# The inverse norms of a pair on GpSimd: 64 roots per row by an integer seed and two correction steps, in place of two calls of the power

## The chip, the cores and the metric

The kernel runs on one core of one Trainium2 chip. The metric is the device time of one execution in microseconds. Engines are called as the profile calls them: PE (TensorE matmul), PEld (its weight loads), DVE (VectorE), ACT (ScalarE), POOL (GpSimd), SP (the queue that issues DMAs).

## The reference

The input x is 4 x 1024 x 128 in float32. First comes a causal attention with 16 heads of 8 and a layer norm. Then six layers follow, each with a local attention (16 heads of 64, windows of 32 that look at themselves and the window before) and a gated feed-forward part, and a closing layer norm. What the change touches is the normalisation of q and k in every one of the six layers:

```python
def l2norm(t):
    return t / jnp.maximum(jnp.linalg.norm(t, axis=-1, keepdims=True), 1e-12)
def attn_layer(x, Wqkv, qs, ksc, Wo):
    q, k, v = jnp.split(x @ Wqkv, 3, -1)     # 16 heads of 64 each
    q = l2norm(q) * qs
    k = l2norm(k) * ksc
    q = q * cos * scale + rotate_half(q) * sin * scale
    k = k * cos * inv + rotate_half(k) * sin * inv
    out = local_attention(q, k, v)
    return out @ Wo
```

So every token has 32 norms a layer: 16 of q and 16 of k.

## The kernel before, in words

`mla_attention` computes the first attention, `local_layers` the six layers, `closing_norm` the last norm. The change is in `local_layers` alone.

There the unit of work is a **pair**: 2 x 128 tokens (halves a = 0 and a = 1) of one batch in one layer. A sequence is four pairs (positions p = 0 to 3), a **round** is one sequence through one layer, and there are 6 x 4 = 24 rounds, so 96 pairs. The four positions of a round are written out in the body of a loop over rounds (`rounds`); the first round stands ahead of the loop. A **step** works on four pairs at once, one stage each: `now` is projected and rotated, `back1` (the pair of the step before) goes through the attention, `back2` through the output projection, `back3` through the feed-forward part; `new` is the next pair, whose first four chunks are already projected at the end of a step. No planner orders the work: each engine's `step` function is its order, and semaphores tie the engines together. An engine that waits holds back all that stands behind it in its own order.

The path of q and k through the engines, with the lines that matter:

- PE projects chunks of 512 columns into three PSUM banks used in turn (`bank_d`, L393). Chunks 0 to 3 are the q and k of half 0 and are made in the step before; chunks 4 to 7 are those of half 1. In the same ring of three banks also stand two banks of the feed-forward part and the two transposes `y` and `y2` (`ring_d`). A bank is filled again when DVE has freed the entry three places before (`fill_d`). At the end of a step the order is chunk 0, chunk 1, chunk 2, chunk 3, `y2`: so chunk 3 needs chunk 0 freed, and `y2` needs chunk 1 freed.
- ACT squares each chunk into `sq` (L606); DVE sums the squares per head into `ss` (L788, once for two chunks) and multiplies the chunk by a table of sines, cosines and scales into `products` (`rotate`, L790), which frees the bank. The rotation of the chunks 0 and 4 waits for `qk_ready` of the same half of the pair before, since `products` is read until then. The rotation of chunk 0 of a round's first pair also waits for `table_ready`.
- POOL adds the two parts of the products (`add_products`, L910, one instruction for each half), clamps the 32 sums of squares (L914), raises them to the power -0.5 (L915), and multiplies (`norm_qk`, L933), which signals `qk_ready`. PE then transposes q and k in the next step (L435): half 0 first, then, after chunk 4, half 1; the first transposes of a half wait for its `qk_ready`.
- Also on POOL: `normalise_x1` (L920 to L924) makes the normalised input `xn` of the feed-forward part of `back3`; its variance comes from DVE (L806), its transposes on PE (L484, `xn`) wait for it, and PE does nothing else until then. `normalise` (L940) scales the softmax of `back1` in two phases, after DVE's `inv_sum` (L770). `make_table` (L900, two instructions) builds the table of the next round in the step p = 3, after DVE has rotated chunk 7.

POOL's order in a step is: add_products(0), inverse_norms(0), normalise_x1, normalise(0), norm_qk(0), normalise(1), at p = 3 make_table, add_products(1), inverse_norms(1), norm_qk(1).

DVE's order is: statistics of `back3`, rotate chunks 4 and 5, shift of softmax phase 0, rotate chunk 6, sum of phase 0, shift of phase 1, rotate chunk 7, sum of phase 1, hidden units, add `y`, rotate chunks 0 to 3 of the new pair, add `y2`.

ACT's order after its copies of the transposed q and k: squares of chunks 4 to 7, exponentials of phase 0, copy of `xn`, exponentials of phase 1, copy of `yT`, the gates (L666), the copies of the transposed softmax, and so on.

`link` gives an instruction a semaphore increment and lets POOL wait for it at once, so that linked instructions follow one another only when each is done.

Of the kernel before, what the change touches and what calls it, by code (L numbers as in the profile page):

```python
# [16 lines left out]
i32 = mybir.dt.int32  # L17
ALU = mybir.AluOpType
ACT = mybir.ActivationFunctionType
AX = mybir.AxisListType  # L20

P = 128
# [4 lines left out]
DEPTH, HEADS, DH, WINDOW = 6, 16, 64, 32  # L27
# [10 lines left out]
RSQRT_MAGIC = 0x5F3759DF  # L38
FLT_MAX = 3.4028235e38
# [73 lines left out]
def local_layers(nc, x_dram, x1_dram, w):  # L113
# [5 lines left out]
    with ExitStack() as ctx:  # L119
        def sb(name, shape, dt=fp32):  # L120
            return ctx.enter_context(nc.sbuf_tensor(name, shape, dt))

        def sem(name):
            return ctx.enter_context(nc.semaphore(name))
# [18 lines left out]
        sq = [sb(f"sq{i}", [P, HEADS, DH]) for i in range(2)]  # L143
# [3 lines left out]
        ss = sb("ss", [P, 2, 2 * HEADS])  # L147
        rnorm = sb("rnorm", [P, 2, 2 * HEADS])
        clamped = sb("clamped", [P, 2, 2 * HEADS])
        minus_half = sb("minus_half", [P, 2 * HEADS])  # L150
        epsilon = sb("epsilon", [P, 2])
        var_eps = sb("var_eps", [P, 2])
        rstd = sb("rstd", [P, 2])
# [48 lines left out]
        a_filled, a_free = sem("a_filled"), sem("a_free")  # L202
        squared = sem("squared")
        var_ready = sem("var_ready")
        qk_ready = sem("qk_ready")
        table_ready = sem("table_ready")
        scores_ready, scores_used = sem("scores_ready"), sem("scores_used")
# [19 lines left out]
        def prev(s):  # L227

            return Step(s.f, s.p - 1) if s.p else Step(s.f - 1, POS - 1)

        def chunk_at(pair, i):

            s = pair.step
            if i < EARLY and pair.lag == 0:
                s = prev(s)
            return ring_d.at(s, chunks[i])
# [5 lines left out]
        def later(n, first=1):  # L242


            return not isinstance(n, int) or n >= first

        def runs(pair):


            return pair.exists  # L250
# [485 lines left out]
        def _(dve):  # L736
# [35 lines left out]
            def rotate(pair, i):  # L772


                if not runs(pair):
                    return
                a, kind, c = chunks[i]
                if i == 0 and pair.p == 0:
                    dve.wait_ge(table_ready, pair.f + 1)
                slot, n = chunk_at(pair, i)  # L780
                bank = bank_d[slot]
                t4 = table[:, 2 * pair.p + a, :, :, :]
                kq = "qk".index(kind)
                if i % 4 == 0 and (later(pair.n)):
                    dve.wait_ge(qk_ready, 2 * pair.n + a - 1)
                dve.wait_ge(squared, 8 * pair.n + i + 1)
                if c:
                    nc.vector.tensor_reduce(ss[:, a, HEADS * kq:HEADS * (kq + 1)], sq[i // 2 % 2][:, :, :], AX.X, ALU.add)  # L788
                head = HEADS * kq + 8 * c
                nc.vector.tensor_tensor(  # L790
                    products[:, a, head:head + 8, :, :].rearrange("p h r (o d) -> p h r o d", o=2),
                    bank[:, :].rearrange("p (h r d) -> p h r d", r=2, d=DH // 2).unsqueeze(3).to_broadcast([P, 8, 2, 2, DH // 2]),
                    t4[:, kq, :, :].rearrange("p (r o) d -> p r o d", o=2).unsqueeze(1).to_broadcast([P, 8, 2, 2, DH // 2]),
                    ALU.mult).then_inc(d_free, 1)
# [74 lines left out]
        def _(pool):  # L869
            links = [0]  # L870

            def link(ins):
                links[0] += 1
                ins.then_inc(p_link, 1)
                pool.wait_ge(p_link, links[0])
# [13 lines left out]
                                                 pattern=[[0, 16], [sign, WINDOW]], channel_multiplier=-sign))  # L889

            link(nc.gpsimd.memset(epsilon[:, :], 1e-5))
            link(nc.gpsimd.memset(minus_half[:, :], -0.5))
            for q in (0, 2):
                nc.gpsimd.memset(mask[32 * q:32 * q + 32, 1, :, 0, 0:WINDOW], MASKED).then_inc(constants_ready, 1)
# [14 lines left out]
            def add_products(s, a):  # L909
                link(nc.gpsimd.tensor_tensor(products[:, a, :, 0, :], products[:, a, :, 0, :], products[:, a, :, 1, :], ALU.add))  # L910

            def inverse_norms(a):

                link(nc.gpsimd.tensor_scalar(clamped[:, a, :], ss[:, a, :], FLT_MAX, 1e-24, ALU.min, ALU.max))  # L914
                link(nc.gpsimd.tensor_tensor(rnorm[:, a, :], clamped[:, a, :], minus_half[:, :], ALU.pow))  # L915

            def normalise_x1(pair):

                pool.wait_ge(var_ready, pair.n + 1)
                link(nc.gpsimd.tensor_tensor(var_eps[:, :], mean_var[:, :, 1], epsilon[:, :], ALU.add))  # L920
                nc.gpsimd.tensor_scalar(neg_mean[:, :], mean_var[:, :, 0], -1.0, 1.0, ALU.mult, ALU.mult)
                link(nc.gpsimd.tensor_tensor(rstd[:, :], var_eps[:, :], minus_half[:, 0:2], ALU.pow))
                for a in range(2):
                    last = nc.gpsimd.tensor_scalar(xn[:, a, :], xs1[pair.par][:, a, :], neg_mean[:, a:a + 1],  # L924
                                                   rstd[:, a:a + 1], ALU.add, ALU.mult)
                last.then_inc(xn_ready, 1)

            def norm_qk(s, a):

                back1 = s.pair(1)  # L930
                if runs(back1):
                    pool.wait_ge(a_filled, ring_a.at(s, f"qk{4 * a + 3}")[1] + 1)
                nc.gpsimd.tensor_tensor(qk_rot[:, a, :].rearrange("p (h d) -> p h d", d=DH),  # L933
                                        products[:, a, :, 0, :],
                                        rnorm[:, a, 0:2 * HEADS].unsqueeze(2).to_broadcast([P, 2 * HEADS, DH]),
                                        ALU.mult).then_inc(qk_ready, 1)
# [7 lines left out]
            def step(s):  # L944
                now, back1, back3 = s.pair(0), s.pair(1), s.pair(3)
                if runs(now):
                    pool.wait_ge(d_free, chunk_at(now, 3)[1] + 1)
                    add_products(s, 0)
                    inverse_norms(0)
                if runs(back3):  # L950
                    normalise_x1(back3)
                if runs(back1):
                    normalise(back1, 0)
                if runs(now):
                    norm_qk(s, 0)
                if runs(back1):
                    normalise(back1, 1)
                if runs(now):
                    pool.wait_ge(d_free, chunk_at(now, 7)[1] + 1)
                    if s.p == POS - 1:  # L960
                        make_table(s.f + 1)
                    add_products(s, 1)
                    inverse_norms(1)
                    norm_qk(s, 1)
                if s.p == POS - 1:
                    nc.gpsimd.sem_clear(p_link)
                    links[0] = 0

            rounds(pool, step)


# [769 lines left out]
```

## Time and profile before

| what | value |
|---|---|
| median of 3 runs | 5035.57 us (5034.55 to 5038.77) |
| the profiled execution's own time | 5033.9 us |
| its span in the trace | 5032.1 us |
| PE busy | 4258.0 us (85%) |
| POOL busy | 3317.2 us (66%) |
| DVE busy | 2925.1 us (58%) |
| ACT busy | 2870.9 us (57%) |
| the layers' stretch | about 930 to 4945 us of the span |

The page gives the busy time of each engine; a busy share is a mean over stages, and the first attention (the first 915 us) leaves POOL nearly idle. A line of a timeline gives start, duration, engine, source line, operation and tiles; in brackets stands the idle time of the engine before it, and what ended it. "issue" is idle time that no wait in the profile explains. Some instructions are drawn to overlap the next one a little: their spans are rounded up, and start-to-start distances are the safer reading.

### The profile page before, as it was taken

Reading aid. Unit: us, or ns where it says so; the run is one execution under the profiler, and the core shown is the slowest. Engines: PE = TensorE matmul, PEld = TensorE weight load, DVE = VectorE, ACT = ScalarE, POOL = GpSimd, SP = SyncE. Lnnn points to the kernel's source line nnn. Section 1 sums busy time; section 2 is a strip of 40 time slices with the busy share of each in tenths; the row PEclk is TensorE's granted clock in tenths of the full one; section 3 lists DMA queues with packets and bytes.
Section 4 is the critical chain, followed back from the end, with each engine's and each line's share of the span. In section 5 each row is a group of like instructions: output and inputs, shape, how many; then the busy total and the mean of one; then the engine's idle time right before and its main releaser. Section 6 shows DMA issues by size and latency. Waiting matters only on the chain. (4 is left out here: it accounts for less than half of the span.)

```text
span 5032.1 us, 165624 instructions
## 1 busy us (share of the span) xinstructions
PE 4258.0 (85%) x68354; PEld 2963.6 (59%) x68806; DVE 2925.1 (58%) x4217; ACT 2870.9 (57%) x4801; POOL 3317.2 (66%) x1514
## 2 busy tenths in 40 slices
PE   5878878688888888888888888888888888888884
PEld 2434444366666666666666666666666666666663
DVE  6565665565655565556555655565556555655564
ACT  2534445356665666666656666666666566655662
POOL 0000000588788888888788888888888888888882
PEclk9988989799999999999999999999999999999997
DMA  0000000222222222222222212222222122212222
GB/s 26 3 14 15 3 15 2 59 55 65 60 53 61 65 60 53 61 65 60 53 61 65 60 53 61 65 60 53 61 65 60 53 61 65 60 53 61 65 60 76
DMA packets 284570, 259.23 MB, mean 52 GB/s; under 512 B 122871, under 2 KB 258508, under 8 KB 271148
## 3 DMA queue, kind: packets, MB, share of 16 engines
q1 hardware_dynamic: 283820, 248.14, 18.3%
q8 instruction: 604, 9.90, 0.8%
q14 instruction: 146, 1.20, 0.1%
HBM read 117.63 MB, written 29.77 MB: 29 GB/s over the span
## 5 line engine op out<-in xcount | busy, mean ns | idle before, releaser
L790 DVE TENSOR_TENSOR products<-bank_d,table 128x1024 f32<-128x1024 f32 x772 | 937.6, 1215 | 787.5 <-ACT sq L606 751.9
L910 POOL TENSOR_TENSOR products<-products 128x2048 f32<-128x2048 f32 x192 | 870.5, 4534 | 373.7 <-DVE products L790 373.6
L915 POOL TENSOR_TENSOR rnorm<-clamped,minus_half 128x32 f32<-128x32 f32 x192 | 1044.1, 5438 | 16.0
L393 PE MATMUL bank_d<-w_qkv,xT 128*128 128x512 f32 x1544 | 832.0, 632 | 9.9 <-DVE products L790 8.5
L606 ACT ACTIVATE sq<-bank_d 128x512 f32<-128x512 f32 x772 | 467.8, 606 | 531.5 <-PE bank_d L393 521.6
L788 DVE TENSOR_REDUCE ss<-sq 128x16 f32<-128x1024 f32 x386 | 469.6, 1217 | 455.4 <-ACT sq L606 455.4
L933 POOL TENSOR_TENSOR qk_rot<-products,rnorm 128x2048 f32<-128x2048 f32 x192 | 695.4, 3622 | 14.9 <-POOL rnorm L915 14.0
L877 POOL MEMSET ident<- 128x128 f32 x1 | 0.2, 205 | 915.2 <-POOLq L1051 915.2
L462 PE MATMUL scores<-kT,qT 64*32 64x64 f32 x24576 | 424.2, 218 | 141.9 <-issue 79.5
L940 POOL TENSOR_TENSOR prob<-prob,inv_sum 128x1024 f32<-128x1024 f32 x192 | 365.0, 1901 | 261.8 <-DVE inv_sum L770 261.8
L435 PE MATMUL bank_a<-ident,qk_rot 128*128 128x128 f32 x3072 | 423.5, 293 | 116.5 <-issue 107.7
L435 PEld LDWEIGHTS bank_a<-ident,qk_rot 128*128 128x128 f32 x3072 | 376.7, 151 | 206.3 <-issue 154.4
L1478 DVE TENSOR_REDUCE part_max<-s_max 128x1 f32<-128x512 f32 (+3 forms) x768 | 398.1, 553 | 150.9 <-PE s_max L1227 105.6
L421 PE MATMUL bank_a<-v_back,probT 64*32 64x64 f32 x12288 | 429.4, 218 | 62.9 <-issue 62.9
L421 PEld LDWEIGHTS bank_a<-v_back,probT 64*32 64x32 f32 x12288 | 361.7, 107 | 158.0 <-issue 146.7
L421 PE MATMUL bank_a<-v,probT 64*32 64x64 f32 x12288 | 436.1, 218 | 11.3 <-issue 11.1
L1399 ACT ACTIVATE a_probT<-s_T 128x1024 f32<-128x1024 f32 x320 | 298.8, 938 | 247.4 <-PE s_T L1242 150.3
L393 PE MATMUL bank_a<-w_qkv,xT 128*128 128x512 f32 x768 | 402.3, 606 | 15.4 <-ACT gate L666 13.8
L462 PEld LDWEIGHTS scores<-kT,qT 64*32 64x32 f32 x24576 | 362.1, 107 | 88.9 <-issue 88.9
L653 ACT ACTIVATE attn<-bank_a 128x512 f32<-128x512 f32 x384 | 229.3, 597 | 271.1 <-PE bank_a L421 271.1
L421 PEld LDWEIGHTS bank_a<-v,probT 64*32 64x32 f32 x12288 | 362.9, 107 | 2.8 <-issue 1.3
L476 PE MATMUL bank_a<-attnT,w_o 128*128 128x256 f32 x1536 | 351.2, 382 | 0.0
(160 smaller groups left out, 7647.4 us busy)
## 6 DMA issues: line engine op xcount, KB each, us to landing
v_back<-v SPq DMA_DIRECT2D x96, 768.0 KB, 5.4
w_qkv<-in_Wqkv_dram SPq DMA_DIRECT2D x25, 1024.0 KB, 5.0
v_back<-v SPq DMA_DIRECT2D x192, 128.0 KB, 5.5
w_qkv<-in_Wqkv_dram SPq DMA_DIRECT2D x25, 512.0 KB, 5.2
xs<-x_layers SPq DMA_DIRECT2D x194, 64.0 KB, 2.0
w_o<-in_Wo_dram SPq DMA_DIRECT2D x24, 512.0 KB, 5.8
xr<-x_layers SPq DMA_DIRECT2D x96, 128.0 KB, 3.1
x<-x SPq DMA_DIRECT2D x96, 128.0 KB, 1.8
```

The costliest lines, as they stand in the source:

```text
L393: nc.tensor.matmul(bank[:, :], xT[:, P * a:P * (a + 1)], w_qkv[:, col:col + 512], start=True, stop=True).then_inc(d_filled if i < 8 else a ...
L421: last = nc.tensor.matmul(bank[32 * win:32 * win + 32, DH * (h - 8 * half):DH * (h - 8 * half + 1)], probT[ph][64 * u:64 * u + 64, hp, 32 ...
L435: last = nc.tensor.transpose(bank[:, P * j:P * (j + 1)], qk_rot[:, a, col:col + P], ident[:, :])
L462: last = nc.tensor.matmul(scores[row:row + 32, hp, u, :], qT[64 * h2:64 * h2 + 64, hp, 32 * win:32 * win + 32], kT[pair.par][64 * h2:64 * ...
L606: nc.scalar.activation(sq[j % 2][:, 8 * c:8 * c + 8, :], bank_d[slot][:, :].rearrange("p (h d) -> p h d", d=DH), ACT.Square).then_inc(squa ...
L788: nc.vector.tensor_reduce(ss[:, a, HEADS * kq:HEADS * (kq + 1)], sq[i // 2 % 2][:, :, :], AX.X, ALU.add)
L790: nc.vector.tensor_tensor(products[:, a, head:head + 8, :, :].rearrange("p h r (o d) -> p h r o d", o=2), bank[:, :].rearrange("p (h r d) ...
L910: link(nc.gpsimd.tensor_tensor(products[:, a, :, 0, :], products[:, a, :, 0, :], products[:, a, :, 1, :], ALU.add))
L915: link(nc.gpsimd.tensor_tensor(rnorm[:, a, :], clamped[:, a, :], minus_half[:, :], ALU.pow))
L933: nc.gpsimd.tensor_tensor(qk_rot[:, a, :].rearrange("p (h d) -> p h d", d=DH), products[:, a, :, 0, :], rnorm[:, a, 0:2 * HEADS].unsqueeze ...
L940: nc.gpsimd.tensor_tensor(prob[ph][:, :, :], prob[ph][:, :, :], inv_sum[:, ph, :].unsqueeze(2).to_broadcast([P, HEADS, 2 * WINDOW]), ALU.m ...
L1478: nc.vector.tensor_reduce(part_max[:, head, col:col + 1], s_max[m % 2][:, 0:width], AX.X, ALU.max).then_inc(max_free, 1)
```

## The change

The two calls of `inverse_norms` in a step (one per half, two instructions each) become one call for both halves (64 values a row, 13 instructions, all linked). In place of the power it takes a seed from the integer value of the float (`x * -0.5 + RSQRT_MAGIC` on the bits; the constant is 0x5F3759DF and was already in the file), then a cubic correction (six instructions) and a Newton step (four). As the sums of half 1 are needed as well, the call stands after `normalise(1)` and waits for a new semaphore, `ss_ready`, which DVE signals at its last sum of squares of the pair. `norm_qk(0)` moves behind it. The new order on POOL is: add_products(0), normalise_x1, normalise(0), normalise(1), inverse_norms of both halves, norm_qk(0), at p = 3 make_table, add_products(1), norm_qk(1).

```diff
--- before.py
+++ after.py
@@ -147,7 +147,10 @@
         ss = sb("ss", [P, 2, 2 * HEADS])
         rnorm = sb("rnorm", [P, 2, 2 * HEADS])
         clamped = sb("clamped", [P, 2, 2 * HEADS])
-        minus_half = sb("minus_half", [P, 2 * HEADS])
+        root_t = sb("root_t", [P, 2, 2 * HEADS])
+        root_u = sb("root_u", [P, 2, 2 * HEADS])
+        one = sb("one", [P, 1])
+        minus_half = sb("minus_half", [P, 2])
         epsilon = sb("epsilon", [P, 2])
         var_eps = sb("var_eps", [P, 2])
         rstd = sb("rstd", [P, 2])
@@ -202,6 +205,7 @@
         a_filled, a_free = sem("a_filled"), sem("a_free")
         squared = sem("squared")
         var_ready = sem("var_ready")
+        ss_ready = sem("ss_ready")
         qk_ready = sem("qk_ready")
         table_ready = sem("table_ready")
         scores_ready, scores_used = sem("scores_ready"), sem("scores_used")
@@ -785,7 +789,9 @@
                     dve.wait_ge(qk_ready, 2 * pair.n + a - 1)
                 dve.wait_ge(squared, 8 * pair.n + i + 1)
                 if c:
-                    nc.vector.tensor_reduce(ss[:, a, HEADS * kq:HEADS * (kq + 1)], sq[i // 2 % 2][:, :, :], AX.X, ALU.add)
+                    ins = nc.vector.tensor_reduce(ss[:, a, HEADS * kq:HEADS * (kq + 1)], sq[i // 2 % 2][:, :, :], AX.X, ALU.add)
+                    if i == 7:
+                        ins.then_inc(ss_ready, 1)
                 head = HEADS * kq + 8 * c
                 nc.vector.tensor_tensor(
                     products[:, a, head:head + 8, :, :].rearrange("p h r (o d) -> p h r o d", o=2),
@@ -889,6 +895,7 @@
                                                  pattern=[[0, 16], [sign, WINDOW]], channel_multiplier=-sign))
 
             link(nc.gpsimd.memset(epsilon[:, :], 1e-5))
+            link(nc.gpsimd.memset(one[:, :], 1.0))
             link(nc.gpsimd.memset(minus_half[:, :], -0.5))
             for q in (0, 2):
                 nc.gpsimd.memset(mask[32 * q:32 * q + 32, 1, :, 0, 0:WINDOW], MASKED).then_inc(constants_ready, 1)
@@ -909,17 +916,32 @@
             def add_products(s, a):
                 link(nc.gpsimd.tensor_tensor(products[:, a, :, 0, :], products[:, a, :, 0, :], products[:, a, :, 1, :], ALU.add))
 
-            def inverse_norms(a):
-
-                link(nc.gpsimd.tensor_scalar(clamped[:, a, :], ss[:, a, :], FLT_MAX, 1e-24, ALU.min, ALU.max))
-                link(nc.gpsimd.tensor_tensor(rnorm[:, a, :], clamped[:, a, :], minus_half[:, :], ALU.pow))
+            def inverse_norms():
+
+                r, x, t, u = (buf[:, :, :].rearrange("p a h -> p (a h)") for buf in (rnorm, clamped, root_t, root_u))
+                tt, ts = nc.gpsimd.tensor_tensor, nc.gpsimd.tensor_scalar
+                link(tt(x, ss[:, :, :].rearrange("p a h -> p (a h)"), one[:, 0:1].to_broadcast([P, 4 * HEADS]), ALU.mult))
+                link(ts(x, x, FLT_MAX, 1e-24, ALU.min, ALU.max))
+                link(ts(r.bitcast(i32), x.bitcast(i32), -0.5, float(RSQRT_MAGIC), ALU.mult, ALU.add))
+
+                link(tt(t, x, r, ALU.mult))
+                link(tt(t, t, r, ALU.mult))
+                link(ts(u, t, 0.375, -1.25, ALU.mult, ALU.add))
+                link(tt(u, u, t, ALU.mult))
+                link(ts(u, u, 1.0, 1.875, ALU.mult, ALU.add))
+                link(tt(r, r, u, ALU.mult))
+
+                link(tt(t, x, r, ALU.mult))
+                link(tt(t, t, r, ALU.mult))
+                link(ts(t, t, -0.5, 1.5, ALU.mult, ALU.add))
+                link(tt(r, r, t, ALU.mult))
 
             def normalise_x1(pair):
 
                 pool.wait_ge(var_ready, pair.n + 1)
                 link(nc.gpsimd.tensor_tensor(var_eps[:, :], mean_var[:, :, 1], epsilon[:, :], ALU.add))
                 nc.gpsimd.tensor_scalar(neg_mean[:, :], mean_var[:, :, 0], -1.0, 1.0, ALU.mult, ALU.mult)
-                link(nc.gpsimd.tensor_tensor(rstd[:, :], var_eps[:, :], minus_half[:, 0:2], ALU.pow))
+                link(nc.gpsimd.tensor_tensor(rstd[:, :], var_eps[:, :], minus_half[:, :], ALU.pow))
                 for a in range(2):
                     last = nc.gpsimd.tensor_scalar(xn[:, a, :], xs1[pair.par][:, a, :], neg_mean[:, a:a + 1],
                                                    rstd[:, a:a + 1], ALU.add, ALU.mult)
@@ -946,21 +968,19 @@
                 if runs(now):
                     pool.wait_ge(d_free, chunk_at(now, 3)[1] + 1)
                     add_products(s, 0)
-                    inverse_norms(0)
                 if runs(back3):
                     normalise_x1(back3)
                 if runs(back1):
                     normalise(back1, 0)
-                if runs(now):
-                    norm_qk(s, 0)
-                if runs(back1):
                     normalise(back1, 1)
                 if runs(now):
+                    pool.wait_ge(ss_ready, now.n + 1)
+                    inverse_norms()
+                    norm_qk(s, 0)
                     pool.wait_ge(d_free, chunk_at(now, 7)[1] + 1)
                     if s.p == POS - 1:
                         make_table(s.f + 1)
                     add_products(s, 1)
-                    inverse_norms(1)
                     norm_qk(s, 1)
                 if s.p == POS - 1:
                     nc.gpsimd.sem_clear(p_link)
```

## Rows read from the trace of the kernel before

**Rows 1.** The page, part 1: busy us and share of the span.

```profile
PE 4258.0 (85%) x68354; PEld 2963.6 (59%) x68806; DVE 2925.1 (58%) x4217; ACT 2870.9 (57%) x4801; POOL 3317.2 (66%) x1514
```

**Rows 2.** Windows: stretch, us, busy us by engine, clock, DMA share, GB/s.

```profile
1100.00:4900.00 3800.00, 3344.82 (x58772) 2444.00 (x59135) 2215.38 (x2638) 2336.31 (x4094) 3125.80 (x1410) 0.97 0.22 60
```

**Rows 3.** Waits in 2000:4000, which holds 48 steps: us, times, longest.

```profile
PE bank_a L484 <- POOL xn L924: 59.5, 36, 1.7
```

**Rows 4.** Groups of POOL by form in 2000:4000: busy us, mean ns.

```profile
L915 POOL TENSOR_TENSOR rnorm<-clamped,minus_half 128x32 f32<-128x32 f32 x96 | 522.0, 5438 | 8.0
L924 POOL TENSOR_SCALAR xn<-xs,neg_mean,rstd 128x128 f32<-128x128 f32 x96 | 42.3, 447 | 5.2
```

**Rows 5.** Timeline of POOL: step p = 1 (first line) and step p = 2.

```profile
2986.64 1.90 POOL L940 TENSOR_TENSOR prob<-prob,inv_sum 128x1024 f32<-128x1024 f32 x1 [0.61 <-DVE inv_sum L770]
...
3016.56 0.19 POOL L920 TENSOR_TENSOR var_eps<-mean_var,epsilon 128x2 f32<-128x2 f32 x1
3016.84 0.19 POOL L921 TENSOR_SCALAR neg_mean<-mean_var 128x2 f32<-128x2 f32 x1
...
3017.81 0.88 POOL L924 TENSOR_SCALAR xn<-xs,neg_mean,rstd 128x128 f32<-128x128 f32 x2
...
3025.12 1.90 POOL L940 TENSOR_TENSOR prob<-prob,inv_sum 128x1024 f32<-128x1024 f32 x1 [0.61 <-DVE inv_sum L770]
3026.98 4.53 POOL L910 TENSOR_TENSOR products<-products 128x2048 f32<-128x2048 f32 x1
3031.60 0.21 POOL L914 TENSOR_SCALAR clamped<-ss 128x32 f32<-128x32 f32 x1
3031.89 5.44 POOL L915 TENSOR_TENSOR rnorm<-clamped,minus_half 128x32 f32<-128x32 f32 x1
3037.49 3.62 POOL L933 TENSOR_TENSOR qk_rot<-products,rnorm 128x2048 f32<-128x2048 f32 x1 [0.16 <-POOL rnorm L915]
```

**Rows 6.** Timeline of PE, start of p = 2 to start of p = 3.

```profile
3005.71 2.00 PE L435 MATMUL bank_a<-ident,qk_rot 128*128 128x128 f32 x16
...
3018.82 0.43 PE L484 MATMUL bank_a<-ident,xn 128*128 128x128 f32 x2 [1.65 <-POOL xn L924]
...
3025.36 1.12 PE L393 MATMUL bank_a<-w_qkv,xT 128*128 128x512 f32 x2
...
3045.37 2.00 PE L435 MATMUL bank_a<-ident,qk_rot 128*128 128x128 f32 x16
```

**Rows 7.** Timeline of PE, end of p = 3 into p = 0.

```profile
3081.31 0.38 PE L484 MATMUL bank_d<-ident,y2T 128*128 128x128 f32 x2
3084.52 0.65 PE L435 MATMUL bank_a<-ident,qk_rot 128*128 128x128 f32 x4 [2.83 <-issue]
...
3111.56 1.13 PE L393 MATMUL bank_a<-w_qkv,xT 128*128 128x512 f32 x2 [0.63 <-ACT gate L666]
```

**Rows 8.** Timeline of ACT: exponentials of phase 1 at p = 2 and p = 0.

```profile
3021.40 1.06 ACT L642 ACTIVATE prob<-prob 128x1024 f32<-128x1024 f32 x1 [1.55 <-DVE prob L760]
...
3108.03 1.06 ACT L642 ACTIVATE prob<-prob 128x1024 f32<-128x1024 f32 x1 [3.33 <-DVE prob L760]
```

**Rows 9.** Timeline of POOL, step p = 3 into p = 0.

```profile
3064.86 1.90 POOL L940 TENSOR_TENSOR prob<-prob,inv_sum 128x1024 f32<-128x1024 f32 x1 [0.61 <-DVE inv_sum L770]
3066.72 4.68 POOL L900 TENSOR_TENSOR table<-rotary,qk_row 128x1024 f32<-128x1024 f32 x2
...
3081.87 3.62 POOL L933 TENSOR_TENSOR qk_rot<-products,rnorm 128x2048 f32<-128x2048 f32 x1 [0.16 <-POOL rnorm L915]
3085.45 4.51 POOL L910 TENSOR_TENSOR products<-products 128x2048 f32<-128x2048 f32 x1
```

**Rows 10.** Timeline of DVE, end of step p = 3.

```profile
3073.93 1.23 DVE L790 TENSOR_TENSOR products<-bank_d,table 128x1024 f32<-128x1024 f32 x1 [5.29 <-ACT sq L606]
3076.62 1.22 DVE L788 TENSOR_REDUCE ss<-sq 128x16 f32<-128x1024 f32 x1 [1.47 <-ACT sq L606]
3077.76 2.56 DVE L790 TENSOR_TENSOR products<-bank_d,table 128x1024 f32<-128x1024 f32 x2
```

## The prediction

> **What bounds the kernel now.** I began with the page's busy shares: PE 85%, POOL 66% [rows 1]. In the stretch of the layers POOL is busy 3126 of 3800 us, 82%, and PE 3345, 88% [rows 2]; so neither is plainly the bound, and single waits have to be read. Among the waits of 48 steps, PE waits 36 times for POOL's `xn`, 1.65 us each, 59.5 us in all [rows 3]: that is every step but p = 0. It is the one wait of PE that names POOL. Its cause is in POOL's order: `xn` stands behind the power of half 0, 5.44 us for 32 values [rows 4]. The timelines show the other places where POOL's end could matter: the transposes of half 1 at the start of the next step (PE, L435), and, at p = 3, the table for DVE.
>
> **What goes.** Per step two clamps and two powers go. From one clamp's start to `norm_qk` it is 0.29 + 5.60 = 5.89 us [rows 5], so 11.8 us of POOL's time a step.
>
> **What comes, X.** Thirteen linked instructions on 64 values: eight with two tensors, five with scalars. Start to start, a linked one takes 0.28 us on 2 values and 0.29 us on 32 [rows 5]. The part per value of a two-tensor instruction comes from the add of products: (4.53 - 0.19) us over 2046 values is 2.12 ns [rows 5], so 64 values add 0.13 us: 0.41 us each. For one tensor, 213 ns at 32 (the clamp [rows 5]) and 447 ns at 128 [rows 4] give at most 2.4 ns a value, so 0.29 to 0.37 us; I take 0.33. X = 8 x 0.41 + 5 x 0.33 = 4.9, with 0.08 us more for the longer gap that `norm_qk` shows before it (5.60 - 5.44 = 0.16 [rows 5]): **5.0 us**. Bounds: 13 x 0.28 = 3.6 us, if 64 values cost no more than 2; and 6.5 us, 0.5 each, since no row shows a multiply-add on integer views or 64 values (the nearest dear row is `xn`'s 447 ns on twice the values). I stay near the linked rows because ten of the thirteen are of their kind and size.
>
> The trace's distance from start to start is longer than its span (0.29 against 0.21 for the clamp [rows 5]), and I took the distance. The Trainium skill, "Perfetto Trace Analysis", section GPSIMD Engine Instruction, says that spans of this engine do not compose and that start-to-start spacing is to be used; the trace agrees. By spans alone X would be 8 x 0.32 + 5 x 0.25 = 3.8 us and the forecast below 5042.
>
> So POOL works about 6.8 us less a step. That alone is worth nothing; what counts is what each waiting engine sees.
>
> **Gain at `xn`.** `normalise_x1` now follows the add directly, 5.9 us earlier, and PE's 1.65 us wait goes [rows 3, 6]. What is late next? In step p = 0 PE does not wait for `xn`, so that step shows it: PE stands for ACT's gates before its next v chunk [rows 7]. From the start of the exponentials of phase 1 to that v chunk it is 3111.56 - 3108.03 = 3.53 us at p = 0 and 3025.36 - 3021.40 = 3.96 us at p = 2 [rows 6 to 8]. The exponentials wait for DVE in both, not for `xn`. So of 1.65 us only **0.43 us** a step is left, at p = 1, 2 and 3.
>
> **POOL's tail.** After `normalise(1)` starts, before: 1.86 to the add, 4.62 to the clamp, 0.29, 5.60 to `norm_qk(1)`, 3.62 for it: 15.99 us. After: 1.86, X = 5.0, 3.58 for `norm_qk(0)` (3081.87 to 3085.45 [rows 9]), 4.62 for the add, 3.62: **18.68 us**, because `norm_qk(0)` has moved behind, and one root call still stands there. `qk_ready` of half 1 comes 2.7 us later relative to the softmax sum. PE starts 0.13 us after the end of `xn` (3017.81 + 0.88 = 3018.69 against 3018.82 [rows 5, 6]); I use this for every signal to PE, and 0.08 for DVE, POOL's own distance between linked instructions (0.29 - 0.21 [rows 5]).
> - p = 1: the signal is at 2986.64 + 18.68 = 3005.32 [rows 5], PE can start at 3005.45. It started at 3005.71 [rows 6] and would at 3005.28 with the gain. So **0.26 us** of the 0.43 is left.
> - p = 2: 3025.12 + 18.68 + 0.13 = 3043.93 against 3045.37 - 0.43 = 3044.94 [rows 5, 6]: slack of 1.0 us, the full 0.43 is kept.
> - p = 0 has no gain at `xn`; its transposes stand further behind POOL, so it costs nothing up to X of about 8.
>
> **The table at p = 3.** This is the part that decides. `make_table` ran straight after `normalise(1)`, from 3066.72 [rows 9]. It now has the whole root call and `norm_qk(0)` ahead of it: 3064.86 + 1.86 + 5.0 + 3.58 + 4.68 = 3079.98. DVE's rotation of chunk 0 of the next round waits for it, at 3073.93 before [rows 10], now at 3080.06, 6.1 us late; behind it on DVE are chunks 1 to 3 and `y2`, and behind their banks PE. Before, DVE sat idle 5.29 us ahead of it and 1.47 us behind it [rows 10]. From row to row DVE takes 1.14 us, 1.22 for the last [rows 10]: chunk 1 is freed at 3080.06 + 1.14 + 1.14 + 1.22 = 3083.56. PE's `y2` uses the bank of chunk 1: 3083.69 in place of 3081.31 [rows 7], **2.38 us late**. The 0.43 us of this step is swallowed. PE's chunk 3 waits too, for chunk 0 (3081.28), but less. The idle 2.83 us of "issue" before the next round's first transposes [rows 7] come after `y2`, so I let them move along.
>
> At the other steps chunk 0 waits for `norm_qk(0)` instead, since it overwrites the products of half 0. By the rows of p = 3 that would be free at 3064.86 + 1.86 + 5.0 + 3.62 = 3075.34 [rows 9], 1.4 us after the start of before. Of the 6.1 us late at p = 3 only 2.4 reach PE, so 3.7 are hidden by the idle time of DVE and the order of the banks; 1.4 us are within that and cost nothing. If that cover is gone, they come back at `y2`. `ss_ready` costs nothing, as DVE's last sum of squares stands before its softmax sum of phase 1, for which POOL has waited anyway. The one memset more stands ahead of the loop and is nothing.
>
> **Sum.** A round: +2.38 (p = 3) - 0.43 (p = 2) - 0.26 (p = 1) = +1.69 us; 24 rounds: +41 us. On the profiled execution's 5033.9 us (span 5032.1, so 1.8 us lie around it) that is 5075. The profiled execution is 1.7 us below the median of the runs, which changes nothing here. **Forecast 5075 us, 0.8% slower.** X counts once in p = 3 and, above 4.8, in p = 1: at X = 3.6 the round is +0.1, at 5.5 about +2.7 (5099), at 6.2 about +4.1 (5132).
>
> **Rivals.**
> - *The loop's end hides the table.* PE idles 2.83 us between `y2` and the next transposes [rows 7]. If this is work that runs whatever `y2` does, up to 2.8 us of lateness vanish in it, and the gains stand: 24 x -0.69 = -17 us, or -27 with the 0.43 of p = 3: about 5012, faster. It decides if the gap shrinks as `y2` comes later. For it: the gap is just larger than my 2.38. Against: the loop's branch stands behind `y2` in PE's order. The Trainium skill, "Runtime: NRT & Kernel Launch", section Instruction fetch mechanics, says that a taken branch to a page not held must fetch it before going on; by that rule the gap starts when the branch is reached and moves with `y2`, which would give the forecast's 5075 and not 5012. No row shows the branch itself. Chance 0.12.
> - *The small instructions are dearer.* At X = 6.5 p = 3 costs 3.88, p = 1 gains nothing and loses 3006.95 - 3005.71 = 1.24, p = 2 0.06: +5.2 a round, 5158. The integer seed and 64 values are unseen; chance 0.15.
> - *They are as cheap as the floor*, X below about 4.0: +0.1 to +0.6 a round, within 0.2%: 5037 to 5048, chance 0.10.
> - *Nothing is gained at `xn`*, since another wait takes it all: 24 x 2.38, 5091, chance 0.08.
> - The forecast's own case: 0.55.
>
> **How the numbers follow.** A measurement of this kernel can tell about 0.2%, 10 us, from no change. The range 5035 to 5135 takes in the floor and X up to 6.2; it leaves out the first rival and the dear end of the second, about 0.2. Faster 0.12, within 0.2% 0.10, slower 0.78.
>
> **What would show it.** Right: the wait for `xn` is gone; PE waits for ACT's gates in all steps; at p = 3 DVE waits some 6 us longer for `make_table` and a wait on DVE's L790 stands ahead of PE's chunk 3 and `y2`; X between the start of the first new instruction and `norm_qk` is 4.6 to 5.5; POOL's busy time falls by some 650 us while the span grows. Wrong: `y2` late but the first transposes of p = 0 not; or an X far off 5; or a wait of PE for `qk_rot` at all steps.

## The result and the profile after

Changed kernel: median 5083.41 us of 4 runs (5079.79 to 5090.41); the kernel before beside it 5037.17 (5034.55 to 5042.20, 4 runs). The ratio is 1.0092, interval 1.0075 to 1.0110: 0.9% slower, 46 us. The forecast was 5075, 0.8% slower. The profiled execution has a span of 5084.7 us against 5032.1.

The page, part 1, of the changed kernel (compare [rows 1]):

```profile
PE 4409.0 (87%) x68806; PEld 2961.2 (58%) x68806; DVE 2908.9 (57%) x4217; ACT 2866.6 (56%) x4801; POOL 2591.8 (51%) x2379
```

POOL works 725 us less and the kernel is 53 us longer. Next the waits in 2000:4000, which holds 47 steps of this kernel and 48 of the one before [rows 3] (engine line <- what it waited for: us, times, longest):

```profile
DVE products L796 <- POOL qk_rot L955: 244.8, 35, 7.0
...
DVE products L796 <- POOL table L907: 142.0, 12, 11.8
...
PEld bank_a L397 <- ACT gate L670: 48.4, 47, 1.0
...
PE bank_a L397 <- ACT gate L670: 29.5, 47, 0.6
PEld bank_d L488 <- DVE products L796: 24.2, 15, 2.0
...
PE bank_d L488 <- DVE products L796: 13.6, 12, 1.1
...
PE bank_d L397 <- DVE products L796: 11.5, 12, 1.4
```

The same two waits for ACT's gates in the kernel before:

```profile
PEld bank_a L393 <- ACT gate L666: 27.6, 48, 1.0
...
PE bank_a L393 <- ACT gate L666: 7.5, 12, 0.6
```

PE's wait for `xn` is gone. PE's matmuls waited for ACT's gates in 12 of the 48 steps before, those of p = 0, and now do in all 47. And there is a new pair: DVE waits for `make_table` 11.8 us, 12 times (once a round), and PE waits for DVE ahead of chunk 3 and ahead of `y2`, also 12 times. The other wait of DVE, for `qk_rot`, stands in the 35 steps that are not p = 3, up to 7.0 us, and brings no wait of PE's matmuls there.

POOL's timeline at p = 3, against [rows 9]:

```profile
3085.24 1.90 POOL L962 TENSOR_TENSOR prob<-prob,inv_sum 128x1024 f32<-128x1024 f32 x1 [4.19 <-DVE inv_sum L774]
3087.10 0.29 POOL L923 TENSOR_TENSOR clamped<-ss,one 128x64 f32<-128x64 f32 x1
3087.48 0.24 POOL L924 TENSOR_SCALAR clamped<-clamped 128x64 f32<-128x64 f32 x1
3087.81 0.24 POOL L925 TENSOR_SCALAR rnorm<-clamped 128x64 int32<-128x64 int32 x1
3088.14 0.32 POOL L927 TENSOR_TENSOR root_t<-clamped,rnorm 128x64 f32<-128x64 f32 x1
3088.54 0.32 POOL L928 TENSOR_TENSOR root_t<-root_t,rnorm 128x64 f32<-128x64 f32 x1
...
3092.01 3.62 POOL L955 TENSOR_TENSOR qk_rot<-products,rnorm 128x2048 f32<-128x2048 f32 x1 [0.17 <-POOL rnorm L937]
3095.59 4.67 POOL L907 TENSOR_TENSOR table<-rotary,qk_row 128x1024 f32<-128x1024 f32 x2
3100.23 4.52 POOL L917 TENSOR_TENSOR products<-products 128x2048 f32<-128x2048 f32 x1
3104.90 3.62 POOL L955 TENSOR_TENSOR qk_rot<-products,rnorm 128x2048 f32<-128x2048 f32 x1 [0.16 <-POOL products L917]
```

X is 3092.01 - 3087.10 = 4.91 us (forecast 5.0); a two-tensor instruction follows its predecessor by 0.40 us (0.41), a scalar one by 0.33 (0.33), and the integer seed costs what the others do. The tail from the start of `normalise(1)` to the end of `norm_qk(1)` at p = 3 contains the table too; `norm_qk(0)` ends 10.39 us and the table 15.02 us after it (forecast 10.5 and 15.1). At the other steps the tail is 18.7 us on average, as forecast.

DVE and then PE at the same place, against [rows 10] and [rows 7]:

```profile
3100.51 1.23 DVE L796 TENSOR_TENSOR products<-bank_d,table 128x1024 f32<-128x1024 f32 x1 [11.83 <-POOL table L907]
3101.65 1.21 DVE L792 TENSOR_REDUCE ss<-sq 128x16 f32<-128x1024 f32 x1
3102.78 2.35 DVE L796 TENSOR_TENSOR products<-bank_d,table 128x1024 f32<-128x1024 f32 x2
```

```profile
3101.79 1.12 PE L397 MATMUL bank_d<-w_qkv,xT 128*128 128x512 f32 x2 [0.87 <-DVE products L796]
3104.04 0.44 PE L488 MATMUL bank_d<-ident,y2T 128*128 128x128 f32 x2 [1.13 <-DVE products L796]
3107.83 1.11 PE L439 MATMUL bank_a<-ident,qk_rot 128*128 128x128 f32 x4 [3.35 <-issue]
3110.86 2.83 PE L439 MATMUL bank_a<-ident,qk_rot 128*128 128x128 f32 x12 [1.93 <-issue]
```

`y2` starts 3104.04 - 3085.24 = 18.80 us after `normalise(1)`; before it was 3081.31 - 3064.86 = 16.45 [rows 7, 9]: 2.35 us late (forecast 2.38). But from `y2` to the next round's first transposes it is now 3.79 us, where the same rows of before give 3.21. That gap was forecast to move unchanged.

Over all rounds, from the starts in the timelines of each kernel (steps are from one start of `normalise(1)` to the next, mean of 23 rounds, us; "p = 3" runs from p = 3 into p = 0):

| kernel | p = 1 | p = 2 | p = 3 | p = 0 | normalise(1) to y2 | y2 to first transposes |
|---|---|---|---|---|---|---|
| before | 38.43 | 39.18 | 46.16 | 43.08 | 16.47 | 2.83 |
| changed | 38.15 | 38.97 | 49.46 | 42.94 | 18.80 | 3.75 |
| a_table_early | 38.16 | 38.74 | 45.91 | 43.05 | 16.20 | 2.88 |
| a_table_first | 38.15 | 38.73 | 49.20 | 42.77 | 18.69 | 3.78 |
| a_longer_root | 39.77 | 39.90 | 51.28 | 43.02 | 20.35 | 3.84 |
| b_table_late | 38.42 | 39.16 | 50.07 | 42.86 | 18.97 | 3.80 |
| b_xn_first | 38.09 | 38.87 | 46.02 | 43.22 | 16.19 | 2.94 |
| b_y2_wait | 38.42 | 39.18 | 47.86 | 43.07 | 17.53 | 3.81 |
| b_c3_wait | 38.32 | 38.99 | 47.29 | 43.12 | 17.70 | 3.05 |
| b_root_in_place | 38.07 | 38.64 | 45.61 | 42.93 | 16.10 | 2.84 |
| b_root_xn_first | 38.06 | 38.66 | 45.87 | 42.97 | 16.22 | 2.89 |

The changed kernel's round is -0.28 - 0.21 + 3.30 - 0.14 = +2.67 us, 61 us over 23 rounds. The layers' start gives 6.6 us back: from POOL's first instruction there to the first `normalise(1)` it takes 62.1 us in place of 68.7. There the first pair's norms lie open, and its `norm_qk(1)` ends 5.5 us earlier after that first instruction; the rest was not traced. The first attention happened to be 3 us shorter in this execution. The rest of the way to 52.6 us, 1 us, lies in the last, incomplete steps and is not taken apart.

### The profile page after: what moved, and what is told of

Same layout as the page of the kernel before. It is cut to its first block and busy times, and to the rows that moved or that the text cites. A ratio compares the mean times of both kernels' runs of the same rounds, so it can differ in the third digit from the quotient of the medians.

```text
span 5084.7 us, 167037 instructions
## 1 busy us (share of the span) xinstructions
PE 4409.0 (87%) x68806; PEld 2961.2 (58%) x68806; DVE 2908.9 (57%) x4217; ACT 2866.6 (56%) x4801; POOL 2591.8 (51%) x2379
## 5 line engine op out<-in xcount | busy, mean ns | idle before, releaser
L439 PE MATMUL bank_a<-ident,qk_rot 128*128 128x128 f32 x3072 | 434.9, 299 | 122.6 <-issue 116.3
L646 ACT ACTIVATE prob<-prob 128x1024 f32<-128x1024 f32 x192 | 203.0, 1057 | 322.0 <-DVE prob L764 321.0
```

Of the source, the lines that this page charges most:

```text
L439: last = nc.tensor.transpose(bank[:, P * j:P * (j + 1)], qk_rot[:, a, col:col + P], ident[:, :])
```

## The experiments

Kernels whose names begin with b are the kernel before with one edit, those with a the changed kernel with one edit. The kernel before was run again beside each group; ratios are to it. The runs of these groups scatter more than the first ones: 5021.6 to 5045.8 us for the kernel before in the first group.

**Table out of the tail (a_table_early).** `make_table` takes a range of tiles. At p = 3, seven of eight tiles are made between `normalise_x1` and `normalise(0)`; DVE reads only the last tile in that step.

```diff
+                if runs(now) and s.p == POS - 1:
+                    make_table(s.f + 1, 0, 7)
                 if runs(back1):
                     normalise(back1, 0)
...
                     if s.p == POS - 1:
-                        make_table(s.f + 1)
+                        make_table(s.f + 1, 7, 8)
...
-                    sp.wait_ge(table_ready, s.f + 1)
+                    sp.wait_ge(table_ready, 2 * (s.f + 1))
...
-                    dve.wait_ge(table_ready, pair.f + 1)
+                    dve.wait_ge(table_ready, 2 * pair.f + 1)
```

> The changed kernel, with seven of the eight tiles of the next table made right after xn at p = 3, in POOL's idle time before the softmax (some 4.2 of 6.2 us), and only the last tile behind norm_qk(0). Table theory: the 11.8 us wait of DVE for the table goes, chunk 0 then waits only for norm_qk(0), which comes 4.7 us earlier, y2 is on time again (16.0 to 16.5 us after the start of normalise(1) in place of 18.8), and only the gains at xn are left: about -1.1 us a round against the kernel before, 5000 to 5012. Rival, POOL's longer tail: the late qk_ready of half 1 costs at every step, so it stays above 5055. Rival, chunk 0 waiting for norm_qk(0) costs as much as the table: 5055 or more as well, with y2 still late.

4997.36 us (6 runs), ratio 0.9925, interval 0.9905 to 0.9945; 3 us better than the expected range. `y2` is on time (16.20). Its waits in 2000:4000:

```profile
DVE products L796 <- POOL qk_rot L956: 336.9, 48, 7.1
...
PEld bank_d L488 <- DVE products L796: 1.2, 5, 0.2
```

DVE now waits for `qk_rot` in all 48 steps, longer in sum than in the changed kernel (336.9 against 244.8 us), and PE's waits for DVE are down to 1.2 us. So chunk 0 waiting up to 7.1 us for `norm_qk(0)` is hidden, as was forecast for 1.4 us of lateness, and the longer tail costs nothing that shows. Against the changed kernel that is 0.9925 / 1.0092 = 0.983, the same root and the same order but for one instruction group.

**The table alone (b_table_late).** The other way round: the kernel before, `norm_qk(0)` early, and only the table made late, by two powers on scratch values ahead of it.

```diff
+                        for width in (32, 16):
+                            link(nc.gpsimd.tensor_tensor(pad[:, 0:width], pad[:, 0:width], minus_half[:, 0:width], ALU.pow))
                         make_table(s.f + 1)
```

> The kernel before, with 8.5 us of other work on POOL (two powers on scratch) ahead of the table at p = 3, so that the table comes as late as in the changed kernel while norm_qk(0) is early. Table theory: y2 comes 18.8 us after the start of normalise(1) in place of 16.5, and the idle time behind it grows by 0.9 us as in the changed kernel: +3.2 us a round, about 5112. If the idle time behind y2 is fixed: +2.3 a round, 5090. Rival, it was norm_qk(0) or POOL's tail: no change or under 0.3%.

5123.65 us (5 runs), ratio 1.0176, interval 1.0156 to 1.0197, where 5112 was expected, 1.0155 of the profiled execution of before. `y2` is at 18.97 and the gap behind it at 3.80, both as in the changed kernel; the p = 3 step is +3.91, of which 0.44 stands behind the first transposes and is not explained. The waits of 2000:4000 look like the changed kernel's:

```profile
DVE products L791 <- POOL table L902: 137.8, 12, 11.6
...
PE bank_d L485 <- DVE products L791: 13.1, 12, 1.1
...
PE bank_d L394 <- DVE products L791: 9.3, 11, 1.2
```

A late table by itself makes the whole loss, without the root and without the new order. Its p = 1 and p = 2 steps are those of before, so it also shows what the changed kernel won back there.

**Which of the two waits (a_table_first).** The table could simply be put back ahead of the root.

```diff
+                    pool.wait_ge(d_free, chunk_at(now, 7)[1] + 1)
+                    if s.p == POS - 1:
+                        make_table(s.f + 1)
                     inverse_norms()
                     norm_qk(s, 0)
-                    pool.wait_ge(d_free, chunk_at(now, 7)[1] + 1)
-                    if s.p == POS - 1:
-                        make_table(s.f + 1)
```

> The changed kernel, with make_table ahead of the root and norm_qk(0) at p = 3, where it stood before. If DVE's chunk 0 waited for the table alone, this would put y2 on time and save the 3.3 us a round: about 5005. My theory now: chunk 0 also waits for norm_qk(0), which overwrites nothing earlier than before only if it is done; with the table ahead, norm_qk(0) ends where the table ended, 15.1 us after the start of normalise(1). So DVE's wait changes its name from table to qk_rot and the time stays within 0.2% of the changed kernel's (ratio to the kernel before 1.007 to 1.011).

5081.08 us (4 runs), ratio 1.0111, interval 1.0095 to 1.0126, at the upper end of what was expected: no better than the changed kernel (1.0092, 1.0075 to 1.0110). The wait has only changed its name:

```profile
DVE products L796 <- POOL qk_rot L955: 392.2, 48, 11.7
```

No wait for the table is left, and the longest wait for `qk_rot` is 11.7 us, where the table's was 11.8. `y2` is at 18.69. Chunk 0 at p = 3 needs both, so what counts is that root, `norm_qk(0)` and table together stand behind `normalise(1)`.

**The gain at xn (b_xn_first).**

```diff
                     add_products(s, 0)
-                    inverse_norms(0)
                 if runs(back3):
                     normalise_x1(back3)
+                if runs(now):
+                    inverse_norms(0)
```

> The kernel before, with normalise_x1 ahead of the clamp and power of half 0 and nothing else changed. My theory: PE's wait of 1.65 us for xn goes at p = 1 to 3, but ACT's gates hold PE next, so 0.43 us a step is gained, three steps a round: -31 us, about 5006. Rival, the whole wait is gained: -1.65 x 72 = -119 us, 4918. Rival, the softmax of phase 0 is now late behind the power and eats it: 5030 to 5050.

5005.00 us (5 runs), ratio 0.9940, interval 0.9921 to 0.9959. The wait for `xn` has gone and PE waits for the gates in 48 steps, as in the changed kernel:

```profile
PEld bank_a L393 <- ACT gate L666: 48.8, 48, 1.0
...
PE bank_a L393 <- ACT gate L666: 29.5, 47, 0.6
```

Removing 1.65 us x 72 = 119 us of waits is worth about 30 us: ACT's table load and gates follow the exponentials whatever `xn` does. In its profiled execution (span 5018.9, at the upper end of its runs) the steps p = 1 and 2 are 0.34 and 0.31 us shorter, less than the 0.43 read from one pair of rows.

**The price of X (a_longer_root).**

```diff
                 link(tt(r, r, t, ALU.mult))
+
+                link(tt(t, x, r, ALU.mult))
+                link(tt(t, t, r, ALU.mult))
+                link(ts(t, t, -0.5, 1.5, ALU.mult, ALU.add))
+                link(tt(r, r, t, ALU.mult))
```

> The changed kernel, with one Newton step more (four instructions, X from 4.9 to 6.45 us). My theory has three places where X counts: the table at p = 3 (+1.54), the transposes of half 1 at p = 1, where POOL is just not late now (+1.4 to 1.5), and at p = 2, where about 0.6 to 1.0 us are spare (+0.5 to 0.9): +3.4 to 3.9 us a round, +82 to +94 us on the changed kernel, 5165 to 5177, with a wait of PE for qk_rot of half 1 at p = 1 and 2. Rival, only the table matters: +1.54 a round, 5120, and no such wait.

5192.33 us (5 runs), ratio 1.0329, interval 1.0310 to 1.0347; 15 us above the upper end. Against the changed kernel p = 1 is +1.62, p = 2 +0.93, p = 3 +1.82, p = 0 +0.08: 4.45 us a round for 1.56 us of X (6.47 against 4.92, means of 96 calls). `y2` is 1.55 late (20.35 against 18.80); of the further 0.27 of p = 3 the gap behind `y2` makes 0.09, and the rest is not explained. The rival, the table alone, falls: the wait that it denies is there, 24 times in the 46 steps of 2000:4000, 12 each in the columns p = 1 and p = 2:

```profile
PE bank_a L439 <- POOL qk_rot L960: 31.1, 24, 1.5
```

So the changed kernel stands at the edge of a second bound: its POOL tail is just not late for the transposes of half 1.

**The gap behind y2: held queue or lateness (b_y2_wait, b_c3_wait).** Both make `y2` about 1 us late in the kernel before, one by a wait right ahead of `y2`, the other by a wait ahead of chunk 3.

```diff
                     pe.wait_ge(a_free, ring_a.at(s, "y2T")[1] + 1)
+                    if s.p == POS - 1 and s.pair(-1).exists:
+                        pe.wait_ge(squared, 8 * s.pair(-1).n + EARLY)
```

```diff
+                if s.p == POS - 1 and runs(back1):
+                    pe.wait_ge(a_free, ring_a.at(s, "OT3")[1] + 1)
                 project_next(3)
```

> The kernel before, with one wait more on PE at p = 3, right before the y2 transposes: for ACT's square of chunk 3, so that y2 comes about 0.9 us later and stands behind a wait that holds PE's queue. If the idle time behind y2 grows by some 0.9 us whenever the queue is held right before y2 (as in the changed kernel, 3.75 us from y2 to the first transposes in place of 2.83), the step costs 0.9 + 0.9 us a round: +43 us, about 5079. Rival, the growth belongs to the longer lateness or to DVE: only 0.9 us a round, +22 us, 5057, and 2.83 us stay from y2 to the first transposes.

> The kernel before, with one wait more on PE at p = 3, ahead of chunk 3 and not ahead of y2: for ACT's last copy of the transposed attention (OT3), so that chunk 3 and y2 come about 1.0 us later, while nothing holds PE's queue right before y2. If the growth of the idle time behind y2 comes from the queue being held right before y2, it is absent here: 2.8 to 2.9 us from y2 to the first transposes, +1.0 us a round, +24 us. Rival, any lateness at the end of the round brings it: 3.7 us or more, +1.9 a round, +45 us, as the wait ahead of y2 did.

b_y2_wait: 5063.37 us (6 runs), ratio 1.0067, interval 1.0050 to 1.0085. b_c3_wait: 5056.69 us (5 runs), ratio 1.0059, interval 1.0046 to 1.0073. The first was expected at 5079 and its rival at 5057, the second at +24 us and its rival at +45: neither median decides, and the two do not differ. The traces part them. PE's timeline of b_y2_wait, then of b_c3_wait:

```profile
3096.74 1.02 PE L393 MATMUL bank_d<-w_qkv,xT 128*128 128x512 f32 x2
3098.53 0.43 PE L484 MATMUL bank_d<-ident,y2T 128*128 128x128 f32 x2 [0.76 <-ACT sq L608]
3102.45 1.11 PE L435 MATMUL bank_a<-ident,qk_rot 128*128 128x128 f32 x4 [3.49 <-POOL qk_rot L935]
```

```profile
3091.33 1.12 PE L393 MATMUL bank_d<-w_qkv,xT 128*128 128x512 f32 x2 [0.81 <-ACT attnT L660]
3092.29 0.38 PE L484 MATMUL bank_d<-ident,y2T 128*128 128x128 f32 x2
3095.42 0.65 PE L435 MATMUL bank_a<-ident,qk_rot 128*128 128x128 f32 x4 [2.75 <-POOL qk_rot L935]
```

From `y2` to the first transposes it is 3.92 us in the one and 3.13 in the other; means 3.81 and 3.05, before 2.83. (The name `qk_rot` in the brackets is inferred by the profile: these transposes are of half 0, which was signalled long before; the same idle time is called "issue" in other rounds.) `y2` was later by 1.06 us in the one, 1.23 in the other, the p = 3 step longer by 1.70 and 1.13. So the growth goes with a wait right ahead of `y2` that holds PE's queue, and hardly with lateness (0.22 us of 3.05). That fits a queue which otherwise runs on to the loop's branch while chunk 3's matmuls (0.86 us from start to start) are still under way; the branch itself is in no view, so this reading is not shown.

What the traces do show is that the gap belongs to the loop's way back. The first of the 24 rounds stands ahead of the loop and falls into it; the last pass leaves it. Behind these two the kernel before has 0.22 us from `y2` to the first transposes, behind the 22 others 2.75 to 3.21 (mean 2.95); the changed kernel has 0.44 and 0.34 against 3.68 to 4.16 (mean 3.90). Behind the first round the same instructions of the loop's body follow as behind the 22. PE in the kernel before, end of the first round:

```profile
1078.29 0.38 PE L484 MATMUL bank_d<-ident,y2T 128*128 128x128 f32 x2
1078.51 1.95 PE L435 MATMUL bank_a<-ident,qk_rot 128*128 128x128 f32 x16
```

The second idle time, inside these transposes, is missing there too.

**Work in the gap (b_y2_repeat).**

```diff
+                for _ in range(9 if name == "y2" and s.p == POS - 1 else 1):
+                    for a in range(2):
+                        last = nc.tensor.transpose(bank[:, P * a:P * (a + 1)], src(a), ident[:, :])
```

> The kernel before, with the two y2 transposes at p = 3 done nine times over, 16 transposes more, 1.8 us of PE work between them and the loop's branch. If the idle time behind y2 is counted from when PE's queue reaches the branch, ahead of the work it has already handed on, the additional work fills the idle time and the first transposes of the next round start no later: within 0.2% of the kernel before. Rival, the idle time is counted from the end of PE's work: +1.8 us a round, +42 us, 5078.

5033.58 us (11 runs), ratio 0.9999, interval 0.9986 to 1.0012: the expected time, but not for the expected reason. PE's timeline:

```profile
3081.05 0.44 PE L443 MATMUL bank_a<-ident,attn 128*128 128x128 f32 x2 [2.84 <-issue]
...
3085.22 2.13 PE L485 MATMUL bank_d<-ident,y2T 128*128 128x128 f32 x18
3089.77 3.49 PE L435 MATMUL bank_a<-ident,qk_rot 128*128 128x128 f32 x16 [2.42 <-issue]
```

The first transposes come 4.55 us after `y2` in place of 3.21 [rows 7], so most of the 1.75 us is not hidden. A second "issue" gap that stood inside these transposes before, behind the first four, is gone (0.21 us from start to start there), and one of 2.84 us stands ahead of `y2` now, at the L443 transposes. The next step, p = 0, is 41.42 us on average in place of 43.08; the mean granted clock of the execution is 0.959 in place of 0.947. What the additional work costs comes back elsewhere, so this run says nothing clean about the gap and is left at that.

**The new root where the power stood (b_root_in_place, b_root_xn_first).** Twelve instructions on 32 values for each half (the copy by `one` left out), `inverse_norms(a)` as in the kernel before; the second kernel has `normalise_x1` ahead of it as well.

```diff
             def inverse_norms(a):
-                link(nc.gpsimd.tensor_scalar(clamped[:, a, :], ss[:, a, :], FLT_MAX, 1e-24, ALU.min, ALU.max))
-                link(nc.gpsimd.tensor_tensor(rnorm[:, a, :], clamped[:, a, :], minus_half[:, :], ALU.pow))
+                r, x, t, u = (buf[:, a, :] for buf in (rnorm, clamped, root_t, root_u))
+                tt, ts = nc.gpsimd.tensor_tensor, nc.gpsimd.tensor_scalar
+                link(ts(x, ss[:, a, :], FLT_MAX, 1e-24, ALU.min, ALU.max))
+                link(ts(r.bitcast(i32), x.bitcast(i32), -0.5, float(RSQRT_MAGIC), ALU.mult, ALU.add))
...
```

> The kernel before in its order, with the power of each half replaced by the new root on 32 values (twelve instructions, about 4.0 us in place of 5.9). xn comes 1.9 us earlier, more than its wait of 1.65, and the tail 1.9 us earlier: the same gain as with xn first, 0.3 to 0.45 us a step at p = 1 to 3, and a few us at the start of the layers, where the first pair's norms lie open: 4998 to 5008. Rival, POOL's busy time counts for itself: 3.8 us a step less, far below 4980.

> Both: the new root for each half on 32 values, and normalise_x1 ahead of the root of half 0. As each alone already removes the wait for xn and ACT's gates come next, the two do not add up: 4995 to 5008, the same as each alone within 0.2%. Rival, they add: below 4980.

4992.26 us (6 runs), ratio 0.9929, interval 0.9914 to 0.9945, and 4991.48 us (6 runs), ratio 0.9924, interval 0.9912 to 0.9937. They do not add up, as expected. Both medians are 4 to 6 us below the expected ranges; the kernel before ran lower in this group too (5027.7). Two forms of one instruction of the root on 32 values, from the groups of b_root_in_place:

```profile
L919 POOL TENSOR_TENSOR root_t<-clamped,rnorm 128x32 f32<-128x32 f32 x96 | 24.2, 252 | 8.0
...
L918 POOL TENSOR_SCALAR rnorm<-clamped 128x32 int32<-128x32 int32 x96 | 20.8, 217 | 8.2
```

With the cheap root the old order is 0.7% faster than the kernel before, and the new order 0.9% slower. These two and a_table_early beat both kernels, and the three do not differ by their intervals. Nor do they part from b_xn_first, which keeps the power (0.9940, 0.9921 to 0.9959): what the faster kernels have in common is the earlier `xn`, and that the cheap root is worth anything beyond it is not shown.

## Why the prediction was right

- **The sign and the size** (5075 against 5083.4, ratio 1.0078 against 1.0092) came from the right place. The step that decided, root and `norm_qk(0)` ahead of the table at p = 3, is shown by b_table_late (it makes the loss alone) and a_table_early (without it the change is a gain).
- **X**: 4.91 for 5.0. The start-to-start distances of the small instructions, and the price per value from the large add, held to 0.01 us each. The spans alone would have given 3.8.
- **y2 late by 2.38**: 2.33 on average (18.80 - 16.47).
- **POOL's tail**: 18.69 for 18.68. **p = 1 bound by POOL**: gain 0.28 for 0.26. **p = 2**: 0.21 on average for 0.43; b_xn_first gives 0.31 there, so the term was too large. It was taken from one pair of rows.
- **The idle time after y2 moves along**: this step was wrong. It grew by 0.92 us a round, 22 us over the run, the largest error. b_y2_wait and b_c3_wait show that it depends on whether PE's queue is held right ahead of `y2`; how much of it the way back of the loop makes, 2.7 us before and 3.5 after, the first round shows (2.95 - 0.22 and 3.90 - 0.44). The rival that the loop's end hides the table falls with it: the gap grew, where the rival needed it to shrink.
- **Chunk 0 waiting for norm_qk(0) is hidden at the other steps**: right in time, by a_table_early. But at p = 3 the text blamed the table alone, and a_table_first shows that `norm_qk(0)` holds chunk 0 just as long if the two are exchanged.
- **Not in the sum**: the 6.6 us at the start of the layers, where POOL's work lies open. A round was +2.67 instead of +1.69, 61 us in place of 41, and the start and a first attention that was 3 us shorter took 10 us of that back. So the right sign and the share of `y2` are earned, and that the total came within 8 us is in part luck: errors of both signs met.
- **The rival of dear instructions** did not come about, X being 4.9. Its mechanism is shown by a_longer_root, p = 1 and p = 2 join in at once; its price was too low: +5.2 us a round were given for X = 6.5, and 2.67 + 4.45 = 7.1 were measured at 6.47. The price given for X = 6.2 is also a slip of the sum: by the text's own terms it is 3.58 + 0.94 - 0.24 = 4.3 a round, about 5137, just outside the range that was to include it.

## What to carry to other kernels

When serial work is shortened and moved, sum what now stands ahead of each signal, not what the engine saves: POOL lost 725 us of work and three signals of a step came later. Look for the rare step with more work in the queue (here one of four makes a table), since the slack of the common steps says nothing about it. When a removed wait is priced, read what the engine waits for in a step that does not have that wait: here it cut 119 us of waits to about 30 us of time.

## What the runs showed of the hardware

- The power on GpSimd costs 5.44 us for 32 values a row (L915 of the kernel before) and 0.70 us for 2 (L922), so about 0.16 us a value; the twelve instructions of the new root on the same 32 values cost less together (7 x 252 ns and 5 x 217 ns of spans, and 0.08 us from each to the next: 3.8 us; integer views cost no more than float).
- At the end of a pass of this loop, of some 5600 instructions of PE, 2.95 to 3.18 us go by from `y2` to the first transposes when no wait stands right ahead of `y2`, and 3.90 to 3.99 us when one does (means over the 22 times that PE goes back, six and five kernels of the table); behind the first round and behind the last pass, where PE does not go back, it is 0.22 us and 0.34 to 0.48. The Trainium skill, "Runtime: NRT & Kernel Launch", section Instruction fetch mechanics, says that a taken branch to a page not held must be fetched before the engine goes on. The gap agrees with that, as it stands only where the loop goes back; what fills it is in no view.
- "issue" gaps are not all of the branch: in the kernel before one of 1.9 to 3.8 us stands at L421, in the middle of the step p = 0, in each of the 23 passes of the loop. Thirty-two more PE instructions brought one of 1.7 to 3.7 us to L443, where none was, in all 23 passes and took one away behind it, with the time as it was (b_y2_repeat). That fits gaps whose place depends on the number of instructions ahead of them, which no run here tests by itself.
